# DLRM tower with on-chip table lookups: lookups for 512 samples at a time instead of 256, tables split by way of PSUM

**Profile.** One profiled execution on the slowest core, in us unless ns is written; L12 is line 12 of the kernel. 1 busy time (PEld: TensorE's weight loads), 2 busy tenths in 40 slices (PEclk: granted clock), 3 DMA queues, 4 the chain that ended last, 5 costly groups with the idle time before them and its releaser, 6 DMA issues.

```text
span 369.8 us, 13744 instructions
## 1 busy us (share of the span) xinstructions
PE 328.3 (89%) x6256; PEld 308.1 (83%) x6256; DVE 242.2 (65%) x195; ACT 167.5 (45%) x217; POOL 255.3 (69%) x270
## 2 busy tenths in 40 slices
PE   0677769689989999999999998999999999999785
PEld 0676757678879998999999987999899998998785
DVE  3859973899168944897188914897189917790332
ACT  2246554355414752557334740565335741475111
POOL 5777877777777777777777777777777777760300
PEclk9988999999999999999999999999999999999999
DMA  5998962565329651566357642765247532740220
GB/s 168 232 244 208 292 168 70 163 140 110 85 64 207 115 127 55 159 148 126 80 148 151 104 103 62 193 126 114 74 151 144 121 89 96 174 57 4 76 64 0
DMA packets 39796, 46.33 MB, mean 125 GB/s; under 512 B 20607, under 2 KB 32602, under 8 KB 39740
## 3 DMA queue, kind: packets, MB, share of 16 engines
q1 hardware_dynamic: 25188, 27.29, 30.9%
q0 software_dynamic: 8416, 16.88, 19.8%
q10 hardware_dynamic: 6136, 1.30, 1.7%
HBM read 38.36 MB, written 7.09 MB: 123 GB/s over the span
## 4 chain that ended last, share of the span: by engine, by line
PE 73%; DVE 7%; issue 5%; DMA 5%; ACTq 4%; ACT 3%; SPq 2%; DVEq 0%
PE look_ps L616 36%; PE gram_ps L643 12%; PE mlp_ps L662 11%; PE turn_ps L627 7%; PE mlp_ps L676 5%; DVE onehot L473 5%; ACTq L384 3%; DMA rows<-in_tbl 2%; ACT vecs L354 2%; DMA dots<-bounce 2%; DMA bounce<-products 2%; SPq L308 1%; ACTq L444 1%; DVE w_lo L533 1%; PE look_ps L759 1%
## 5 line engine op out<-in xcount | busy, mean ns | idle before, releaser
L328 POOL DMA_INDIRECT rows<-in_tbl,ids_sb x256 | 250.4, 978 | 79.5 <-issue 76.6
L473 DVE TENSOR_TENSOR onehot<-ids_wide,row_ps 125x2048 fp32r<-125x2048 int32 x80 | 180.3, 2282 | 27.3 <-PE look_ps L616 26.4
L616 PE MATMUL look_ps<-onehot,table_hi 125*128 125x256 f32 x640 | 168.7, 300 | 25.4 <-DVE onehot L473 15.8
L616 PE MATMUL look_ps<-onehot,table_lo 125*128 125x256 f32 x640 | 161.9, 289 | 0.0
L616 PEld LDWEIGHTS look_ps<-onehot,table_hi 125*128 125x128 f32 x640 | 126.4, 198 | 30.8 <-issue 23.5
L616 PEld LDWEIGHTS look_ps<-onehot,table_lo 125*128 125x128 f32 x640 | 126.8, 198 | 0.2 <-issue 0.2
L354 ACT ACTIVATE vecs<-look_ps 128x256 f32<-128x256 f32 x80 | 54.0, 701 | 112.0 <-PE gram_ps L643 51.2
L354 ACT ACTIVATE vecs<-turn_ps 128x512 f32<-128x512 f32 x64 | 80.9, 1263 | 39.1 <-PE turn_ps L627 39.1
L486 DVE COPY products<-gram_ps 128x432 f32<-128x432 f32 x32 | 19.4, 605 | 74.1 <-PE gram_ps L643 64.7
L643 PEld LDWEIGHTS gram_ps<-vecs 128*27 128x27 f32 x4096 | 43.8, 104 | 18.6 <-issue 10.5
L643 PE MATMUL gram_ps<-vecs 128*27 128x27 f32 x4096 | 53.3, 192 | 6.8 <-issue 6.0
(11 more groups left out here) (70 smaller groups left out, 172.5 us busy)
## 6 DMA issues: line engine op xcount, KB each, us to landing
ids_wide<-in_ids_t SPq DMA_DIRECT2D x40, 256.0 KB
bounce<-products SPq DMA_DIRECT2D x7, 864.0 KB, 4.0
rows<-in_tbl,ids_sb POOLq DMA_INDIRECT x256
rows<-in_tbl SPq DMA_DIRECT2D x6, 448.0 KB
products<-in_tbl SPq DMA_DIRECT2D x4, 448.0 KB
dots<-bounce SPq DMA_DIRECT2D x42, 26.0 KB
dots<-bounce ACTq DMA_DIRECT2D x42, 26.0 KB
dots<-in_dense_t SPq DMA_DIRECT2D x8, 128.0 KB
```

Of the source, the lines that this page charges most:

```text
L328: nc.gpsimd.indirect_dma_start(out=rows[:, buffer, at, :], out_offset=None, in_=table[f], in_offset=bass.IndirectOffsetOnAxis(ap=ids_sb[:, ...
L473: nc.vector.tensor_tensor(onehot[:, x % ONEHOTS], ids_wide[0:TP, w % IDS_BUFFERS, x % IDS_BATCH, :].unsqueeze(1).to_broadcast([TP, M, NS]) ...
L616: last = nc.tensor.matmul(look_ps[x % 2][:], part[:, x, m, :], onehot[:, x % ONEHOTS, m, :], start=(m == 0 and part is table_hi), stop=(m ...
```

**Starting point.**

- Time, median of 3: 371.2 us (369.59 to 372.99)
- Profiled execution, its time: 371.59 us
- Profiled execution, its span: 369.8 us
- TensorE (PE) busy: 328.3 us, 89%
- GpSimd (POOL) busy: 255.3 us, 69%
- VectorE (DVE) busy: 242.2 us, 65%
- ScalarE (ACT) busy: 167.5 us, 45%

**Task.**

```python
e = jnp.stack([tbl_0[ids[:, 0]], ..., tbl_25[ids[:, 25]]], axis=1)      # (2048, 26, 128)
sd = jnp.einsum('bfd,bd->bf', sparse_values, dense_features)
ss = jnp.einsum('bfd,bgd->bfg', sparse_values, sparse_values)
pairs = ss[:, iu, ju]
z = jnp.concatenate([dense_features, sd, pairs], axis=1)
h = jnp.concatenate([z, r_dense_features], axis=1)
h = jnp.maximum(h @ W_top1 + b_top1, 0.0)
h = jnp.maximum(h @ W_top2 + b_top2, 0.0)
y = h @ W_top3
```

**Change tried.** A lookup is made for 512 samples (a double, two iterations) at once: 16 matmuls of 512 columns for a table, with the one-hot matrix in two halves of four row groups each. The vectors of the later iteration wait in a new SBUF tensor `staged` and are copied into `vecs` when the Gram units before have read it. Of double d + 1, half of the tables are looked up ahead, during d, and also wait there. All ten lookups of the first double come before the first Gram unit. Their ids are loaded once and spread over the partitions by matmuls. Every table has its own landing area (in space that later holds other things), ScalarE copies it to the two PSUM banks of the Gram units as well, and VectorE subtracts from that copy. The gathers have 9 chunk buffers instead of 12 and wait for no table. All reads of the diagonals but the last are issued by SyncE. In the last iteration both units of the first part come before the fifth chunk is turned.

```diff
-ROW_BUFFERS = 12
-STAGINGS = 3
+ROW_BUFFERS = 9
 IDLE_MATMULS = 12
-IDS_BATCH = 2
-IDS_BUFFERS = 3
+IDS_BUFFERS = 2
...
+        onehot_space = sb("onehot", [P, ONEHOTS, MH, WIDE], fp32r)
         onehot = onehot_space[0:TP]
         table_hi = sb("table_hi", [TP, X, M, D], fp32r)
+
+        with nc.sbuf_tensor("table_raw", [TP, X, M, D], fp32) as table_raw:
+            pass
         table_lo = sb("table_lo", [TP, X, M, D], fp32r)
         vecs = sb("vecs", [D, NS, V])
+        staged = sb("staged", [D, 15, NS])
...
+        look_ps = [ps(f"look_ps{b}", [P, WIDE]) for b in range(2)]
...
-        staging = [rows[0:TP, 8:10].rearrange("p r f d -> p (r f d)"), rows[0:TP, 10:12].rearrange("p r f d -> p (r f d)"),
-                   products[0:TP].rearrange("p v g -> p (v g)")[:, 0:M * D]]
-        assert len(staging) == STAGINGS
-
-        def area_of(x):
-            return (x + 2) % STAGINGS
+        raw = [table_raw[:, x] for x in range(X)]
+
+
+        raw_ps = [bank[0:TP].rearrange("p g v -> p (g v)") for bank in gram_ps]
...
+        EARLY = 5
+
+        def second_of(x):
+            return staged[:, 2 * x + 1 if x < EARLY else EARLY + x]
+
+        def tables_ahead(i):
+
+            d, tables = ((i + 1) // 2, (2, 3, 4)) if i % 2 else (i // 2, (7, 8, 9))
+            return d, tables if i and d < DOUBLES else ()
+
+        def tables_between(i):
+
+            d, tables = ((i + 1) // 2, (5, 6)) if i % 2 else (i // 2 + 1, (0, 1))
+            return d, tables if d < DOUBLES else ()
...
-                    sp.dma_start(staging[a][part], source[part]).then_inc(table_landed[a], DMA)
-
-            def load_ids_wide(w):
-                i, n = w // BATCHES, w % BATCHES
-                if w >= IDS_BUFFERS:
-                    sp.wait_ge(onehot_ready, (w - IDS_BUFFERS + 1) * IDS_BATCH)
-                sp.dma_start(ids_wide[:, w % IDS_BUFFERS],
-                             ids_t[n * IDS_BATCH:(n + 1) * IDS_BATCH, i * NS:(i + 1) * NS].partition_broadcast(P)
-                             ).then_inc(ids_wide_landed[w % IDS_BUFFERS], DMA)
+                    sp.dma_start(raw[x][part], source[part]).then_inc(table_landed[x], DMA)
+
+            def load_ids_wide(v):
+                d, x = 1 + v // X, v % X
+                if d >= DOUBLES:
+                    return
+                if v >= IDS_BUFFERS:
+                    sp.wait_ge(onehot_ready, 2 * (X + v - IDS_BUFFERS + 1))
+                sp.dma_start(ids_wide[:, v % IDS_BUFFERS:v % IDS_BUFFERS + 1],
+                             ids_t[x:x + 1, d * WIDE:(d + 1) * WIDE].partition_broadcast(P)
+                             ).then_inc(ids_wide_landed[v % IDS_BUFFERS], DMA)
...
-                    pool.wait_ge(table_lo_ready, 9)
                 for at in range(CHUNK):
-                    f = gathered[n % CHUNKS * CHUNK + at]
+                    g = n % CHUNKS * CHUNK + at
                     nc.gpsimd.indirect_dma_start(
-                        out=rows[:, buffer, at, :], out_offset=None, in_=table[f],
-                        in_offset=bass.IndirectOffsetOnAxis(ap=ids_sb[:, tile, f:f + 1], axis=0),
+                        out=rows[:, buffer, at, :], out_offset=None, in_=table[gathered[g]],
+                        in_offset=bass.IndirectOffsetOnAxis(ap=ids_sb[:, tile, g:g + 1], axis=0),
                     ).then_inc(rows_landed[buffer], DMA)
...
             def prepare_table(x):
-                act.wait_ge(table_landed[area_of(x)], (x // STAGINGS + 1) * 2 * DMA)
-                copy(table_hi[:, x].rearrange("p m d -> p (m d)"), staging[area_of(x)]).then_inc(table_hi_ready, 1)
-
-            def place(i, x):
-                act.wait_ge(looked_up, i * X + x + 1)
-                if x == 0 and i:
-                    act.wait_ge(gram_ready, i * UNITS)
-                copy(vecs[:, :, G + 1 + x], look_ps[x % 2][:]).then_inc(looked_moved, 1)
+                act.wait_ge(table_landed[x], 2 * DMA)
+                copy(table_hi[:, x], raw[x]).then_inc(table_hi_ready, 1)
+
+            def raw_to_ps(x):
+                if x:
+                    act.wait_ge(table_lo_ready, x)
+                for h in range(2):
+                    copy(raw_ps[h], raw[x][:, h * MH:(h + 1) * MH].rearrange("p m d -> p (m d)")).then_inc(raw_in_ps, 1)
+
+            def take(d, x):
+
+                act.wait_ge(looked_up, 2 * (d * X + x + 1))
+                if d:
+                    act.wait_ge(chip_placed, (2 * d - 1) * X + (2 if x < 2 else EARLY if x < EARLY else X))
+                bank = look_ps[x % 2]
+                if d == 0 or x >= EARLY:
+                    copy(vecs[:, :, G + 1 + x], bank[:, 0:NS]).then_inc(chip_placed, 1)
+                    copy(second_of(x), bank[:, NS:]).then_inc(looked_moved, 1)
+                else:
+                    copy(staged[:, 2 * x:2 * x + 2].rearrange("d a s -> d (a s)"), bank[:]).then_inc(looked_moved, 1)
+
+            def place_first(d):
+                act.wait_ge(looked_moved, d * X + EARLY)
+                copy(vecs[:, :, G + 1:G + 1 + EARLY].rearrange("d s x -> d x s"),
+                     staged[:, 0:2 * EARLY:2]).then_inc(chip_placed, EARLY)
+
+            def place_second(d, tables):
+                act.wait_ge(looked_moved, (d + 1) * X)
+                x, n = tables[0], len(tables)
+                at, step = (EARLY + x, 1) if x >= EARLY else (2 * x + 1, 2)
+                copy(vecs[:, :, G + 1 + x:G + 1 + x + n].rearrange("d s x -> d x s"),
+                     staged[:, at:at + (n - 1) * step + 1:step]).then_inc(chip_placed, n)
...
             prepare_table(0)
+            raw_to_ps(0)
             prepare_table(1)
-            for i in range(PAIRS):
...
-                            relu2(i - 2, 0)
-                        place_dense(i)
-                    elif x == 3:
-                        turn(i, 0)
-                        if i >= 2:
-                            relu2(i - 2, 1)
-                        if i:
-                            read_dots(i - 1)
-                    elif x == 5:
-                        turn(i, 1)
-                    elif x == 6 and i:
-                        split(i - 1)
-                    elif x >= 7:
-                        turn(i, x - 5)
+            prepare_table(2)
+            for x in range(X):
+                if x + 1 < X:
+                    raw_to_ps(x + 1)
+                if x + 3 < X:
+                    prepare_table(x + 3)
+                take(0, x)
+                if 1 <= x <= FILLS:
+                    turn(0, x - 1)
+                if x == FILLS:
+                    place_dense(0)
+            act.wait_ge(w1_summed, 1)
...
+            def second_half_of_512(i):
+                d = i // 2
+                to_come, tables = tables_ahead(i)
+                act.wait_ge(gram_ready, i * UNITS)
+                place_second(d, (0, 1))
+                if to_come < DOUBLES:
+                    take(to_come, 0)
+                    take(to_come, 1)
+                if i >= 2:
+                    relu2(i - 2, 0)
+                place_second(d, (2, 3, 4))
+                turn(i, 0)
+                for x in tables[0:1]:
+                    take(to_come, x)
+                if i >= 2:
+                    relu2(i - 2, 1)
+                turn(i, 1)
+                place_second(d, (5, 6, 7, 8, 9))
+                for x in tables[1:2]:
+                    take(to_come, x)
+                place_dense(i)
+                turn(i, 2)
+                if i < LAST:
+                    split(i - 1)
+                turn(i, 3)
+                for x in tables[2:3]:
+                    take(to_come, x)
+                turn(i, 4)
+
+            def first_half_of_512(i):
+                d, tables = tables_ahead(i)
+                act.wait_ge(gram_ready, i * UNITS)
+                take(d, 5)
+                relu2(i - 2, 0)
+                turn(i, 0)
+                take(d, 6)
+                relu2(i - 2, 1)
+                place_first(d)
+                take(d, tables[0])
+                turn(i, 1)
+                place_dense(i)
+                take(d, tables[1])
+                turn(i, 2)
+                split(i - 1)
+                turn(i, 3)
+                take(d, tables[2])
+                turn(i, 4)
...
         @block.vector
         def _(dve):
             def prepare_table(x):
                 dve.wait_ge(table_hi_ready, x + 1)
-                nc.vector.tensor_tensor(table_lo[:, x].rearrange("p m d -> p (m d)"), staging[area_of(x)],
-                                        table_hi[:, x].rearrange("p m d -> p (m d)").bitcast(fp32),
-                                        ALU.subtract).then_inc(table_lo_ready, 1)
-
...
+                dve.wait_ge(raw_in_ps, 2 * x + 2)
+                for h in range(2):
+                    half = slice(h * MH, (h + 1) * MH)
+                    done = nc.vector.tensor_tensor(table_lo[:, x, half].rearrange("p m d -> p (m d)"), raw_ps[h],
```

(194 more changed lines are left out.)

222 lines of the change are left out of this document (75 added, 147 removed).

**After the run.** The edit cost 7.4% of the run time.

The changed kernel takes 395.72 us (median of 10 runs, 394.5 to 398.66) against 369.3 us for the kernel before beside it (10 runs): a ratio of 1.074, 95% interval 1.0695 to 1.0785. It is 7% slower, outside the range that was given. The profiled execution has a span of 394.3 us, 24.5 us more than before. Every ratio here leaves out runs that took over 1.5% more than the fastest of the same kernel; where such runs pull a median up, the single times are given.

The account below looks back on a forecast made before the run. TensorE and the gathers were taken to set the pace together, TensorE reaching the last chunk at 333 to 337 us; 335 + 5.5 + 19.6 us gives 360 us, plus 1.8 us as time: 362 us, range 354 to 372 us.

Parts of the forecast that it names:

- The length of the opening: Before the first Gram unit: VectorE's 20 one-hot matrices and ten subtractions, nearly 6 us a table, move it from 54 to about 70 us.
- the credit: First double: twice as many lookups are done in the opening, which otherwise would cost TensorE about 20 us.
- the sum: Whole kernel: 335 us to the last chunk, 5.5 us, 19.6 us to the span's end, 1.8 us more as time: 362 us.
- The sure gain at the end: After the last turn: the second part of the last products written about 5.5 us after it, against 11.4 us before.
- The width of the lookups: 30 later lookups on TensorE: 512 columns to a matmul, 3.4 to 3.6 us instead of 3.84 us, saving perhaps 10 to 15 us.
- The floor of the gathers: GpSimd: 256 gathers of 1.28 us, 327 us in all, put a floor near 331 us for the last chunk.
- the prediction's way to slower: Each iteration: ScalarE's bunched copies and nine chunk buffers hold gathers up 2 to 3 us; time 377 us; slower by over 1%: 0.11.
- ScalarE's copies: Starts of iterations: extra placing copies, some 16 us in all, make TensorE wait 2 to 4 us in each.

**Why the prediction was wrong.**

**The main cause.** The change does all ten lookups of the first 512 samples before the first Gram unit. That makes the opening 22.2 us longer (iteration 0 ends at 88.9 us instead of 66.7 us), and it arrives at the end: iterations 1 to 6 give back only 2.4 us of it. Adding as many lookups (the first 256 samples looked up twice) and nothing else to the opening of the kernel before made iteration 0 end 23.0 us later and the kernel take 396.87 us against 372.35 us, a ratio of 1.070, where the change has 1.074.

**The length of the opening was forecast rightly.** First Gram unit near 70 us was the forecast, 70.35 us came. The reason was half of it: the forecast named VectorE, which builds 20 one-hot matrices of 2.28 us, but TensorE is as full there, with 5.5 us for a table (3.9 us of lookup, 1.05 us to spread ids, 0.6 us for a turn); in the stretch from 20 to 50 us TensorE was busy 29.16 us and VectorE 28.32 us of 30.

**The step that failed is the credit for it.** The prediction said that the lookups done early "otherwise would cost TensorE about 20 us", and had TensorE reach the last chunk at 333 to 337 us. It turned it at 366.30 us. The forecast's own pace does not give its figure: from 70 us, seven iterations of 38 to 40 us lead to 336 to 350 us for the first Gram unit of the last iteration, and in the kernel before the last turn came 5.3 us behind that (335.30 and 340.56 us). The 338.83 us of the row before, plus 16 us of later start, less the 20 us, is 335 us: the figure rests on the credit. And the credit fails, as the lookups of 512 samples must be complete before the Gram units of the first 256 of them. So the schedule still puts five lookups of 512 samples into each of iterations 1 to 5, as much as ten of 256, and three into iteration 6. That is 56 lookups of 256 for iterations 1 to 6, against 60 before, and these iterations nearly keep their length: 243.2 us against 245.6 us. The iteration that is relieved is the last, and there the relief brought nothing. With 14.4 us of lookups cut from the last iteration of the kernel before, the time stayed at 370.21 us against 370.71 us (ratio 0.998, 0.9931 to 1.0022): the products go to HBM and their diagonals come back, and ScalarE splits them 13.3 us after iteration 6's end where it was 14.7 us before, with TensorE's turns waiting behind it for up to 5.07 us. TensorE's granted clock fell too, from 1.00 to 0.77 in this stretch, which by my estimate took back about 2.5 us. The profile before gave no hint of this: its chain of work ran almost over TensorE alone there, busy 27.89 of 29 us. So work was moved from a place where taking it away brings nothing to a place where it is paid in full.

**The last iteration was taken for granted.** No term of the sum stood for it, as the prediction took TensorE's 38 to 40 us an iteration straight to the last chunk. It got 5.9 us longer to its last turn (34.2 us against 28.3 us), without a lookup in it. Two Gram units now stand ahead of the fifth turn and delay ScalarE's split and the first layer. With only the order of the last iteration put back, its last turn came at 357.91 us, 8.4 us earlier, and the kernel took 390.05 us, a ratio of 1.051. That took the last iteration to 26.1 us, below the 28.3 us before the change, so the order alone accounts for this loss. TensorE, with idle time in between, also had a granted clock of 0.50 from 344 to 362 us; idle matmuls held it at 1.00 and shortened the span by 2.4 us, net of the time that they take themselves.

**The sure gain at the end was mis-sized.** It was argued from a last turn at 338.83 us before. That row was the turn of the last chunk but one; the last is at 340.56 us, so the second part was written 9.7 us after it and not 11.4 us. From the last turn to the end took 29.2 us before and 28.0 us after: 1.2 us were gained, and the forecast had 25.1 us for this stage.

**The width of the lookups brought almost nothing.** The forecast was 3.4 to 3.6 us for a table of 512 samples; it measures 3.8 to 4.1 us, against 3.84 to 4.10 us for two of 256. So the 10 to 15 us that the forecast took off for it are missing as well. A matmul starts every 0.23 us with 512 columns and every 0.12 us with 256. The fixed part that a wider matmul could save is about 0.01 us.

**The detour by way of PSUM** is not the cause: with the subtraction made straight from the raw table in SBUF the kernel took 392.87 us, and the span was 3.0 us shorter.

**The floor of the gathers** was right as a floor and irrelevant. The last gather was issued at 333.8 us, and its chunk waited until 366 us. TensorE set the pace, as the prediction's way to slower had it in part, but not for its reason: an iteration takes 40.5 us against 40.9 us, no 2 to 3 us more, and GpSimd waited for TensorE 12.5 us in all without being late for anything.

**ScalarE's copies** were forecast to cost TensorE 2 to 4 us of waits in each iteration, and that was right at its lower end: in iterations 1 to 6 TensorE waited 11.7 us for them, about 2 us in each, against 1.7 us in all before. All its waits there together grew from 9.1 to 15.7 us. That is most of why four lookups of 256 fewer, 7.7 us of TensorE's work at 1.92 us each, shortened the six iterations by only 2.4 us. These are the changed kernel's waits between 90 and 330 us (total, times, longest, in us):

```profile
PE turn_ps L745 <- ACT vecs L370: 7.6, 6, 1.3
PE look_ps L735 <- ACT staged L370: 3.7, 3, 2.1
PE gram_ps L761 <- ACT vecs L370: 0.4, 1, 0.4
```

What stays open: how much of TensorE's work in iterations 1 to 6 would have to go for the end to follow. Cutting six lookups there, about 20 us of work, gave 8 to 9 us of time. In its profiled execution, the longest of four, iteration 6 ended only 3.0 us earlier, and TensorE stood still inside Gram units for 21.1 us instead of 10.8 us; what the shorter executions did is not known. Nor is it shown what the relief of the last iteration would bring with the clock kept up.

**What to carry to other kernels.**

Work that is done earlier is not work saved: ask which stretch loses it and which wait would end last there afterwards, and cut it there on the kernel before, if you can, as a test. A longer opening is paid in full when the stretch behind it is full on one engine, even if another engine seems to set the same pace. An engine that is full in a stretch, and almost alone on the chain that ended last, can still be relieved there for nothing: other waits and a lower clock take the place. Measure what a wider matmul saves by the time from start to start; the busy times of overlapping records exaggerate it.

**What was not expected of the hardware.**

- TensorE can stand still inside a straight run of Gram matmuls with nothing between the halves, for 3.23 us at 347.68 us and 2.12 us at 370.05 us in the changed kernel. No semaphore or operand is named for it. Four idle matmuls before each of eight Gram halves near the end, with more around them and the granted clock at 1.00, brought "issue" before Gram matmuls from 10.8 us down to 6.3 us. A fetch of instructions is a guess; no run isolates it. The Trainium skill ("Runtime: NRT & Kernel Launch", section "Instruction fetch mechanics") says that instructions are refilled in blocks of 256 and that the cost is mostly hidden; whether these gaps are such refills no run here shows.
- Taking matmuls out of a full stretch can give nothing back, as the granted clock falls with them. With 14.4 us of lookups cut from the last iteration of the kernel before, it fell from 1.00 to 0.77 there, the four matmuls of a turn took 1.12 us at 325.74 us and 0.66 us before the change at 335.90 us, and the time stayed within 0.7%. With 70 fewer matmuls of 512 columns in the opening of the changed kernel it fell to 0.70 from 50 to 75 us in the profiled execution, matmuls of 512 columns then started 0.43 us apart instead of 0.23 us, and the first Gram unit came at 72.61 us against 70.35 us. That was the longest of four executions (394.9 us; the shortest took 386.44 us), and the others have no profile.
